# Attention with a routed feed-forward: the router's rows turned by DMA in place of TensorE

### What does this kernel compute?

```python
def layernorm(x): return (x - mean(x)) / sqrt(var(x) + 1e-5)

Q = ctx @ wq; K = ln_x @ wk; V = ln_x @ wv          # ln_x = layernorm(x)
out = softmax(Q @ K.T) @ V
x = x + tanh(g_xattn) * out

xt = layernorm(x)
scores = xt @ Wg.T                                   # router, 8 experts
topk_scores, topk_idx = top_k(scores, 2)
y_e = (silu(xt @ W1[e].T) * (xt @ W2[e].T)) @ W3[e].T
x = x + tanh(g_ffn) * sum(topk_scores * y_e over the two experts)
```

### Which lines change?

The eight TensorE turns of a step and the ScalarE copy are taken out. SyncE issues two transposing DMAs from `xn2r` to `xn2_t` in their place, after the loads of x and the context of the step. The router product is written at the head of step n+1, where it stood at the end of step n: its neighbours on TensorE stay the same. SyncE's loop runs two steps longer.

```diff
-        s_t2 = sem("s_t2")
-        s_t2_copied = sem("s_t2_copied")
+        s_xt = sem("s_xt")
...
-        t2_ps = bank[6].bitcast(F16).rearrange("p (h c s) -> p h c s", h=2, c=KD)
...
+            def turn_rows(m, k):
+
+                wait_alone(sp, s_xn2, m + 1)
+                wait_alone(sp, s_rt, m)
+                for t in range(KT):
+                    sp.dma_start_transpose(xn2_t[:, :, :, t * P:(t + 1) * P].rearrange("p h c s -> p (h c) s"),
+                                           xn2r[:, k, t, 0:D].bitcast(F16)).then_inc(s_xt, 16)
...
                 if on(m + 2):
                     load_ctx(m + 2, k)
+                if on(m - 2):
+                    turn_rows(m - 2, k)
                 if on(m + 1):
                     load_w12(m + 1, i + k, 1 - k)
-                if k == 0:
+                if k == 0 and on(m):
                     load_w3(i)
             for m in range(6):
-                step(m, m // 2, m % 2, lambda m: True)
+                step(m, m // 2, m % 2, lambda m: m >= 0)
...
-            for m in range(B - 4, B):
+            for m in range(B - 4, B + 2):
                 step(m, m // 2, m % 2, lambda m: m < B)
...
                 if on(n - 2):
-                    act.wait_ge(s_t2, n - 1)
-                    act.activation(xn2_t, t2_ps, ACT.Copy).then_inc(s_t2_copied, 1)
 
                     act.wait_ge(s_x2, n - 1)
...
             def step(n, i, k, on):
+                if on(n - 3):
+                    pe.wait_ge(s_xt, 16 * KT * (n - 2))
+
+                    at_least(pe, s_place, n - 3)
+                    if on(n - 2):
+                        pe.wait_ge(s_scale, n)
+                    pe.wait_ge(s_wg, 2)
+                    for t in range(KT):
+                        for q, (a, b) in enumerate(PARTS):
+                            for c in range(KD):
+                                ins = pe.matmul(rt_ps[:, t * E:(t + 1) * E], xn2_t[:, a, c, t * P:(t + 1) * P], wg[b][:, c, :],
+                                                start=(q == 0 and c == 0), stop=(q == 2 and c == KD - 1))
+                    ins.then_inc(s_rt, 1)
...
-                if on(n - 2):
-                    pe.wait_ge(s_xn2, n - 1)
-                    at_least(pe, s_t2_copied, n - 2)
-                    for h in range(2):
-                        ins = turn(t2_ps[:, h], xn2r[:, k, :, h * D // 2:(h + 1) * D // 2].bitcast(F16), KT, KD, ident16)
-                    ins.then_inc(s_t2, 1)
...
-                if on(n - 2):
-                    pe.wait_ge(s_t2_copied, n - 1)
-
-                    at_least(pe, s_place, n - 2)
...
```

### Where does the old version spend its time?

One profiled execution on the slowest core, in us unless ns is written; L12 is line 12 of the kernel. 1 busy time (PEld: TensorE's weight loads), 2 busy tenths in 40 slices (PEclk: granted clock), 3 DMA queues, 4 the chain that ended last, 5 costly groups with the idle time before them and its releaser, 6 DMA issues.

```text
span 633.4 us, 15059 instructions
## 1 busy us (share of the span) xinstructions
PE 557.6 (88%) x3946; PEld 423.9 (67%) x3947; DVE 312.1 (49%) x1010; ACT 311.6 (49%) x501; POOL 253.0 (40%) x261
## 2 busy tenths in 40 slices
PE   4998877887887139999999999999999999999993
PEld 3877766666765117677777777777777777777772
DVE  1487776676778754333444433433344444334331
ACT  2899778777797403333333333333333333333331
POOL 4157666666677621222332222222222322222222
PEclk9998989889897659999999999999999999999998
DMA  6566656746554246798677777776777777777764
GB/s 203 162 192 216 198 180 183 236 137 186 173 188 157 95 132 91 117 122 117 116 115 118 119 117 113 118 116 112 117 115 110 118 119 116 117 115 117 118 111 57
DMA packets 191014, 86.46 MB, mean 137 GB/s; under 512 B 155408, under 2 KB 184848, under 8 KB 190992
## 3 DMA queue, kind: packets, MB, share of 16 engines
q1 hardware_dynamic: 173344, 63.76, 45.8%
q0 software_dynamic: 13296, 18.23, 17.8%
q10 hardware_dynamic: 4352, 4.20, 2.0%
HBM read 27.59 MB, written 23.66 MB: 81 GB/s over the span
## 4 chain that ended last, share of the span: by engine, by line
PE 65%; POOL 11%; issue 8%; DVE 5%; DMA 3%; another core or an unknown queue 3%; ACT 2%; SPq 2%; DVEq 1%; POOLq 0%; ACTq 0%
PE psum L757 38%; PE psum L795 20%; PE psum L673 5%; POOL rows_by_expert L487 5%; POOL rstd L505 2%; DMA arena<-arena 1%; ACT arena L543 1%; POOL neg_mean L503 1%; POOL shift L508 1%; DVE xa L907 1%; DMA arena<-in_wkT 1%; DVE stats L913 1%; PE psum L658 1%; DVE w_lo L835 1%
## 5 line engine op out<-in xcount | busy, mean ns | idle before, releaser
L757 PE MATMUL psum<-w_hi,arena 128*128 x1136 | 217.6, 314 | 12.5 <-DMA arena<-rows_by_expert 12.3
L526 POOL DMA_INDIRECT out<-arena,id_s x71 | 110.3, 1554 | 293.4 <-DMA out<-arena,id_s 188.0
L1020 DVE SCALAR_TENSOR_TENSOR arena<-psum,h_factor,arena 128x704 f32<-128x704 f32 x71 | 67.5, 951 | 190.0 <-PE psum L757 187.3
L757 PEld LDWEIGHTS psum<-w_hi,arena 128*128 128x128 f16 x1136 | 111.1, 98 | 67.9 <-issue 14.5
L757 PE MATMUL psum<-w_lo,arena 128*128 x568 | 131.8, 314 | 0.0
L642 ACT ACTIVATE arena<-arena 128x704 f16<-128x704 f32 x71 | 56.1, 790 | 145.9 <-DVE arena L1020 143.8
L637 ACT ACTIVATE arena<-psum,g_unscale 128x704 f32<-128x704 f32 x71 | 60.2, 847 | 112.3 <-PE psum L757 72.6
L795 PE MATMUL psum<-w_hi,arena 128*128 x781 | 108.6, 273 | 3.3 <-DMA arena<-arena 3.3
L795 PEld LDWEIGHTS psum<-w_hi,arena 128*128 128x128 f16 x781 | 76.4, 98 | 18.5 <-issue 3.9
L757 PEld LDWEIGHTS psum<-w_lo,arena 128*128 128x128 f16 x568 | 55.8, 98 | 29.6
L487 POOL DMA_INDIRECT rows_by_expert<-xn2r,slot_i x64 | 65.4, 1022 | 18.3 <-issue 18.3
(11 more groups left out here) (128 smaller groups left out, 565.1 us busy)
## 6 DMA issues: line engine op xcount, KB each, us to landing
w_in<-in_W1T SPq DMA_DIRECT2D x8, 704.0 KB
w_in<-in_W2T SPq DMA_DIRECT2D x8, 704.0 KB, 4.2
w_in<-in_W3T SPq DMA_DIRECT2D x8, 640.0 KB
xa<-in_x SPq DMA_DIRECT2D x16, 256.0 KB
arena<-in_ctxT SPq DMA_DIRECT2D x16, 256.0 KB
out<-xa ACTq DMA_DIRECT2D x16, 256.0 KB
arena<-rows_by_expert SPq DMA_TRANSPOSE x71
meta<-rows_by_expert SPq DMA_DIRECT2D x71, 8.0 KB
```

The costliest lines, as they stand in the source:

```text
L526: pool.indirect_dma_start(out=out[:, :], out_offset=bass.IndirectOffsetOnAxis(ap=id_s[:, k4:k4 + 1], axis=0), in_=y_s[:, k, :], in_offset= ...
L757: ins = pe.matmul(ps[:, b, :], xg_t[:, k, x_part, c, :], w[w_part][:, c, bass.ds(e * H + b * HB, HB)], start=(q == 0 and c == 0), stop=(q ...
L1020: dve.scalar_tensor_tensor(out=hid, in0=u_ps, scalar=h_factor[:, bass.ds(i, 1)], in1=act_g, op0=ALU.mult, op1=ALU.mult).then_inc(s_hmul, 1)
```

### How long did it take before?

| what | us |
|---|---|
| median of 3 runs | 636.97 (635.89 to 637.13) |
| the profiled execution's own time | 635.34 |
| its span in the trace | 633.4 |
| TensorE busy | 557.6 (88%) |
| VectorE busy | 312.1 (49%) |
| ScalarE busy | 311.6 (49%) |
| GpSimd busy | 253.0 (40%) |

### Faster or slower?

The edit cost 7.6% of the run time.

The kernel takes 683.63 us in place of 636.43 (medians of 10 and 10 runs): a ratio of 1.0757, 95% interval 1.0725 to 1.079, or 47.2 us more. The profiled execution took 680.12 us, its span is 678.2.

A forecast was written before the change was run, and what follows sets the result against it. While batches are handled, a loop through GpSimd and VectorE was taken to set the 13.2 us step. Eight W3 steps could cost 8 us, counted as 5, plus 2 for the last batch: 637 + 7 = 644 us, range 635 to 657.

The forecast's parts named there:

- The direction: Whole kernel: slower at 0.65, same at 0.2, faster at 0.15.
- The transfer's length: Rows to transposed rows: two transfers need about 4 us, against 1.9 from the turn's start to the copy's end.
- The search on VectorE: MAX8 of the router's scores: 1.0 us later in steps with W3; without W3 the added 2 us just fit.
- the step without W3, which was to hide the transfer: Batch steps without a W3 load: the 2 us more just fit into 2.01 us of VectorE slack.
- its slack of 2.0 and 3.55 us: VectorE's idle time ahead of MAX8 after the router product, 3.55 and 2.01 us in two steps.
- the late search: Batch loop through GpSimd and VectorE: MAX8 starts 0.99 to 1.04 us after the last scatter; variances behind it release GpSimd.
- The removed work: Turning and copying in each step, 0.62 us of TensorE and 1.00 us of ScalarE: off the path, removal shortens nothing.

### Why was the prediction wrong?

**The main cause.** The transfers take the router's rows from ready to product in 4.4 to 6.8 us (6.0 on average), where the turns and the copy took 2.0 to 4.1 (2.7), and TensorE waits for them in program order with the z and v products, the first work of the next batch's attention, behind the router product. It stands idle there 4.7 us a step (39.5 + 3.2 us in nine steps), then runs those products mostly at 1.2 GHz (granted 0.56 to 0.71 in place of 1.00, 6.0 us on average for what had taken 3.7). What waits for the products comes late by that: ScalarE's normalizing, which makes the next rows, and VectorE's statistics of x, for which SyncE's load of x waits, with the next transfers behind it in SyncE's order. The step grows from 13.15 to 16.08 us in the middle of the batches, and the last batch's rows come 41.4 us later, against 44.8 us between the two profiled executions' spans. That the way of the rows sets the step is shown by two runs that shortened it and left the order of all engines that compute: with one transfer of two, so that a batch's second half is routed by the scores of its first, the kernel took 666.8 us, 16.9 less (half the traffic is gone there too, worth some 5 us by the 10 named next, an estimate), and with the transfers issued ahead of the loads 667.2 us, 16.4 less. That most of it isn't the traffic is shown by the same transfers beside the old turns, read by nobody: 646.5 us, 10 of the 47. The Trainium skill, in "TensorE: Matmul & The Clock Gate", section "Loop structure matters more than you think", shows a long wait for a DMA ahead of the matmuls as the order in which they run cold; this trace agrees, with a granted clock of 0.57 behind 5.15 us without a matmul.

**The direction was right, the size was not.** The prediction said 644 us, 7 slower; it was 47 slower.

**The transfer's length** was put at about 4 us in a step without a W3 load, and its landing at 6.4 us after the rows in a step with one. Measured from the rows to the product, steps with W3 took 5.3 to 6.4 us, and steps without it 6.2 to 6.8, since SyncE issued 1.4 to 2.1 us after the rows, behind the step's load of x; only the one that had no x left to load took 4.4. So the term was right where the queue is full and too small by up to 2.8 us where it was thought quiet. The Trainium skill, in "VectorE: DVE Perf Modes", section "The three transpose paths", gives 390 ns for a 128 x 128 block of bf16 on TensorE and 1309 ns by the transposing DMA; this trace agrees in direction, with 0.62 us on TensorE and 1.00 us of copying for eight such blocks of float16 against 4.4 us from the first issue to the product in that quick step.

**The search on VectorE** was forecast to be late by 0 us in steps without W3 and 1.0 us in steps with it, half a microsecond on average. It started 6.0 us after the rows on average before (eight steps from 67 to 159 us), and 6.9 us after them now, in the seven steps from 79 to 175 us: 0.8 us later with W3 and 1.0 without. So the step without W3, which was to hide the transfer, did not.

**What failed is the list of those who wait.** The prediction charged the late rows to VectorE's search alone, and counted its slack of 2.0 and 3.55 us against them. It left out TensorE, which needs the rows first: what stands behind the router product in its order is the next batch's first work. On that way there was slack too, the 2.2 us a step for which ScalarE stood idle ahead of its normalizing before; a product 3.3 us later and z and v products 2.3 us longer are more than that, and the idle time is gone. The time shows in a place where the prediction had nothing: from GpSimd's scale to ScalarE's normalizing there were 0.2 to 0.45 us before, and there are 1.8 to 3.4 us now, 2.4 on average. These 2.1 us and the 0.9 us of the search make up, but for 0.1, the 2.93 us by which a middle step grew.

Whether the late search set the pace before the change, as the prediction took it, is not shown. With the variances taken ahead of it in the kernel before, so that GpSimd no longer waited for them, the kernel took 1.0034 of its time (0.9992 to 1.0075); but VectorE's half of the next rows still stood behind the search, and GpSimd waited for that instead, 19.9 us in six steps. Either way the idle time ahead of the search was no measure of the slack of the step.

**The removed work,** 0.62 us of TensorE and 1.00 us of ScalarE a step, was said to shorten nothing. No run measured that alone; with both engines less busy over the batches than before, nothing speaks against it.

**Why moving the wait did not help.** The obvious repair, the router product behind the z and v products, took 679.3 us: TensorE then waited 3.3 us a step for the search, which had run beside those products. Taking the variances ahead of the search as well gave 678.1 us, and moving the search a step later 695.7, with 5.4 us of waiting a step ahead of the ranks. In each of these TensorE's order met another result that was not there yet, and it ran its next products at a granted clock of 0.55 to 0.72 in all steps but one from 70 to 207 us. Whether the lower clock or the wait weighs more stays open: with matmuls on constant data in the wait the clock was whole in five steps of nine and the kernel took 679.0 us, but the filling was itself 3 to 4.5 us of work in the same order.

### What carries over to other kernels?

When a result is made by another engine with a longer latency, list all engines that wait for it in program order and what stands behind each wait; the slack at one of them is not the slack of the step. A transfer between two products of a step-by-step pipeline can close the chain from step to step, as it did here. Asking for its result later means that the other dependences have to be followed again: three orders that took one wait away here put another in its place. Where such a transfer must stay, issue it ahead of the loads that stand in the same order, above all of one that waits for another engine; that gave back a third of the loss here.

### What did the runs show of the hardware?

Two transposing transfers of 128 x 512 float16 from SBUF to SBUF took 2.5 us to issue; the product that waits for them started 4.4 to 5.1 us after the first issue in steps without W3, and 5.1 to 6.0 us after it in steps with W3, behind that load and the 256 KB loads of x and the context.

In the kernel before, VectorE's search started 6.03 to 6.12 us after the rows in seven of eight steps from 79.59 to 172.64 us, up to 3.6 us after the router product's end, and in those seven 0.98 to 1.08 us after the last scatter's end. With the transfers ahead of the loads it started 6.14 to 6.21 us after the rows in seven of nine steps, although there the product started 4.6 to 5.6 us after them. But the eighth of the steps before, at 178.37 us, has it 0.48 us before the last scatter ends, and in the kernel after the change one search starts at 198.06 us, 0.05 us before that end, so the scatters don't hold it in general. What does was not found, nor what it costs the kernel before.
